# A two-layer bidirectional GRU ranker: the two halves of the batch run half a layer apart

**Profile.** One profiled execution on the slowest core, in us unless ns is written; L12 is line 12 of the kernel. 1 busy time (PEld: TensorE's weight loads), 2 busy tenths in 40 slices (PEclk: granted clock), 3 DMA queues, 4 the chain that ended last, 5 costly groups with the idle time before them and its releaser, 6 DMA issues.

```text
span 1149.3 us, 14181 instructions
## 1 busy us (share of the span) xinstructions
PE 985.6 (86%) x4995; PEld 442.1 (38%) x5010; DVE 658.2 (57%) x1102; ACT 453.2 (39%) x658; POOL 428.5 (37%) x399
## 2 busy tenths in 40 slices
PE   1777777776689997598999987899799999999996
PEld 0222222222223322133222221222277777777773
DVE  4333243343346775477998999988874434434341
ACT  0333244342245553254755564466641212121222
POOL 6777777777777777403000049500000000000000
PEclk9988799887889999799999999999999999999998
DMA  5999997779998999924322332333312121212110
GB/s 103 71 105 71 69 96 105 77 100 61 58 85 135 102 90 86 88 70 141 124 99 105 110 110 74 110 111 110 115 35 78 39 78 39 78 39 78 39 44 0
DMA packets 35419, 95.55 MB, mean 83 GB/s; under 512 B 11630, under 2 KB 14762, under 8 KB 35372
## 3 DMA queue, kind: packets, MB, share of 16 engines
q0 software_dynamic: 11520, 23.62, 33.2%
q1 hardware_dynamic: 23852, 71.28, 18.0%
HBM read 78.88 MB, written 15.86 MB: 82 GB/s over the span
## 4 chain that ended last, share of the span: by engine, by line
PE 56%; POOL 18%; DMA 9%; issue 9%; DVE 5%; ACT 2%; DVEq 0%; SPq 0%; ACTq 0%
PE ps L623 20%; POOL work L381 18%; PE ps L483 11%; DMA layer_h_T<-h 6%; PE ps L509 6%; PE ps L518 5%; PE ps L487 5%; PE ps L653 4%; DMA work<-in_emb_item,ids_ok 3%; PE ps L629 2%; DVE work L950 1%; DVE work L942 1%; DVE work L955 1%; PE ps L492 1%; DVE h L960 1%
## 5 line engine op out<-in xcount | busy, mean ns | idle before, releaser
L381 POOL DMA_INDIRECT work<-in_emb_item,ids_ok x312 | 310.9, 996 | 99.5 <-issue 94.2
L509 PE MATMUL ps<-h,wh 64*64 64x512 f32 x960 | 137.9, 625 | 35.1 <-DVE h L960 35.1
L483 PE MATMUL ps<-work,wx 128*64 128x512 f32 x608 | 152.4, 623 | 0.6 <-ACT XH L769 0.6
L942 DVE SCALAR_TENSOR_TENSOR work<-ps,bhh,XH 128x512 f32<-128x512 f32 x60 | 44.9, 749 | 157.5 <-PE ps L518 157.5
L623 PE MATMUL ps<-x_hi,w_lo 128*128 128x512 f32 x330 | 131.2, 398 | 2.1 <-DVE w_lo L1064 2.1
L623 PE MATMUL ps<-x_hi,w_hi 128*128 128x512 f32 x330 | 129.1, 391 | 0.0
L623 PE MATMUL ps<-x_lo,w_hi 128*128 128x512 f32 x330 | 129.1, 391 | 0.0
L518 PE MATMUL ps<-h,wh 64*64 64x512 f32 x480 | 125.7, 602 | 0.0
L468 PE MATMUL ps<-ident,work 128*128 128x128 f32 x240 | 47.4, 330 | 88.6 <-DMA work<-in_emb_item,ids_ok 75.0
L840 ACT ACTIVATE h<-ps,b 128x512 f32<-128x512 f32 x30 | 20.5, 688 | 185.3 <-PE ps L629 150.7
L948 DVE TENSOR_TENSOR work<-work,ps 128x512 f32<-128x512 f32 x120 | 82.3, 685 | 3.8
(11 more groups left out here) (180 smaller groups left out, 1497.9 us busy)
## 6 DMA issues: line engine op xcount, KB each, us to landing
work<-layer_h_T SPq DMA_DIRECT2D x60, 512.0 KB, 4.0
layer_h_T<-h SPq DMA_DIRECT2D x60, 256.0 KB, 8.5
w1r<-in_w SPq DMA_DIRECT2D x16, 960.0 KB, 4.8
work<-in_emb_item,ids_ok POOLq DMA_INDIRECT x312, 8.4
act_rows<-small_ids SPq DMA_DIRECT2D x30, 128.0 KB, 7.5
w2r<-in_w SPq DMA_DIRECT2D x17, 128.0 KB, 2.2
E<-in_emb_item,ids_ok POOLq DMA_INDIRECT x32
wx<-in_wih SPq DMA_DIRECT2D x2, 192.0 KB
```

Of the source, the lines that this page charges most:

```text
L381: pool.indirect_dma_start(dst, None, table, bass.IndirectOffsetOnAxis(ap=idx.bitcast(U32), axis=0)).then_inc(done, 16)
L483: nc.tensor.matmul(ps_rz[bank][rows, c, :], wx[l][:, f, gate, :], x[f][:, cols], start=True, stop=False, skip_group_check=True)
L509: last = nc.tensor.matmul(ps_rz[bank][rows, c, :], wh[l][f * H:(f + 1) * H, 0, gate * H:(gate + 1) * H], h[f * H:(f + 1) * H, old, c, :], ...
L942: V.scalar_tensor_tensor(t_buf[:, c, :], ps_hn(c, own), bhh[:, l, 2:3], r[l][:, c, :], ALU.add, ALU.mult)\
```

**Old kernel.**

| what | us |
|---|---|
| median of 3 runs (1146.2 to 1150.01) | 1148.26 |
| the profiled execution's own time; its span | 1151.28; 1149.3 |
| busy over the span: PE, DVE, ACT, POOL | 985.6, 658.2, 453.2, 428.5 |
| PE busy in 60 to 150; granted clock | 69.18 of 90; 0.83 |
| PE busy in 350 to 390; granted clock | 40.00 of 40; 1.00 |
| PE busy in 450 to 480; granted clock | 20.59 of 30; 0.86 |
| VectorE's waits for stores of h in 395 to 485, 5 times | 32.9 |
| first issue of a store of h | 53.1 |
| last wait of the chain of waits for a gather of the session: start, length | 305.39, 17.86 |
| items on the chain start every (700 to 720, GpSimd normalising) | 6.53 |
| last item of the GRU on the chain; first long dense product | 821.42; 833.70 |

**Task.**

```python
sess = concat([emb_item[past_interactions_sess], emb_act[past_actions_sess]], axis=2)   # 1024 x 30 x 256
sess = bigru_layer(sess, ...)        # H = 64 in each direction
sess = bigru_layer(sess, ...)        # its x at step t: forward h[t] and backward h[t] of the layer before
pooled_sess = max(sess, axis=1)
# one step of one direction:
r = sigmoid(x @ Wr + h @ Ur + b); z = sigmoid(x @ Wz + h @ Uz + b)
n = tanh(x @ Wn + bn + r * (h @ Un + cn))
h = (1 - z) * n + z * h
# then: 15 features of 128 (item, pooled past items, price, city, ..., their products, pooled_sess),
x = batchnorm(concat(features)); y = relu(x @ w1.T + b1)            # 1920 -> 1852
y = batchnorm(concat([cont, y, sums of features, ...])); y = relu(y @ w2.T + b2)
out = sigmoid(y @ wout + bout)
```

**Change tried.** In the diff the first loop over ORDER is TensorE's, the second ScalarE's, and cell is VectorE's. The items come in another order: chunk 0's first half of layer 0 alone; its second half in turn with chunk 1's first half; chunk 0's layer 1 first half in turn with chunk 1's second half; and so on, until chunk 1's second half of layer 1 runs alone. Gathers come by chunk. h has four slots per chunk and is stored two steps at a time, in rows of 4 KB; layer 1's x is loaded in four DMAs per item, issued by ScalarE two steps ahead. The groups of layer 0's transposes and the feature transposes share one PSUM bank, which ScalarE empties; the features are spread over items of layer 1, and GpSimd gathers the past items there.

```diff
+ORDER = [(0, 0, S) for S in range(HALF)]
+for k in range(HALF):
+    ORDER += [(0, 0, HALF + k), (0, 1, k)]
+for k in range(HALF):
+    ORDER += [(1, 0, k), (0, 1, HALF + k)]
+for k in range(HALF):
+    ORDER += [(1, 0, HALF + k), (1, 1, k)]
+ORDER += [(1, 1, HALF + k) for k in range(HALF)]
+AT = {item: q for q, item in enumerate(ORDER)}
+ALONE = AT[1, 1, HALF]
...
+PAST_ISSUED = (None, 4, 5, 7, 8, 10, 11, 12, 14, 15)
...
-    h0_dram = nc.dram_tensor("layer0_h_T", (T, P, B), F32, kind="Internal").ap()
+    h0_dram = nc.dram_tensor("layer0_h_T", (C, 2, PAIRS, H, 2, CW), F32, kind="Internal").ap()
...
-            h = gb("h", [P, 2, C, CW])
+            h = gb("h", [P, C, 4, CW])
...
-            def store_h(S, to):
-
-                sp.wait_ge(s_h, 2 * S + 4)
-                sp.dma_start(h0_dram[S, 0:H, :], h[0:H, to].rearrange("p c b -> p (c b)")).then_inc(s_hs[1 - to], 16)
-                sp.dma_start(h0_dram[T - 1 - S, H:P, :], h[H:P, to].rearrange("p c b -> p (c b)"))\
-                    .then_inc(s_hs[1 - to], 16)
+            def store_pair(c, p):
+
+                sp.wait_ge(s_h[c], 2 * p + 2)
+                for f in range(2):
+                    sp.dma_start(h0_dram[c, f, p].rearrange("r s b -> r (s b)"),
+                                 h[f * H:(f + 1) * H, c, p % 2 * 2:p % 2 * 2 + 2].rearrange("r s b -> r (s b)"))\
+                        .then_inc(s_hs[c][p % 2], 16)
...
+            for i in range(C * PAIRS):
+                c, j = i // PAIRS, i % PAIRS
+                for f in range(2):
+                    if i >= 4:
+                        pool.wait_ge(s_t, (i - 4) * 2 + f + 1)
+                    for b in range(4):
+                        gather(ring[:, i % 4, f, b, :], col(2 * j + f)[:, 4 * c + b:4 * c + b + 1], d["emb_item"],
+                               s_gath[i % 4][f])
...
+            for q, (l, c, S) in enumerate(ORDER):
+                ahead = None
+                if l == 0 and S < HALF and (c == 0 or S == 0):
+                    for f in range(2):
+                        transpose_quarter(c, S, f)
+                elif l == 0 and c == 0 and S > HALF:
+                    ahead = S - HALF
+                    transpose_quarter(1, ahead, 0)
...
+                else:
+                    pe.wait_ge(s_xs[c][S % 2], 64 * (S // 2 + 1))
+                    x_product(q, [xs[:, c, S % 2, f, :] for f in range(2)])
+                if ahead is not None:
+                    transpose_quarter(1, ahead, 1)
+                if q in JOB_AT:
+                    feature_job(JOB_AT[q])
+                if q in SUM_AT:
+                    row_sums(SUM_AT[q])
+                h_product(q)
...
+            def load_x(c, S):
+
+                dst, done = xs[:, c, S % 2], s_xs[c][S % 2]
+                for f, step in ((0, S), (1, T - 1 - S)):
+                    other_step = T - 1 - step
+                    if step == T - 1 - S and S < 2:
+                        act.dma_start(dst[0:H, f], h[0:H, c, step % 4]).then_inc(done, 16)
+                    else:
+                        act.dma_start(dst[0:H, f], h0_dram[c, 0, step // 2, :, step % 2]).then_inc(done, 16)
+                    if other_step == T - 1 - S and S < 2:
+                        act.dma_start(dst[H:P, f], h[H:P, c, other_step % 4]).then_inc(done, 16)
+                    else:
+                        act.dma_start(dst[H:P, f], h0_dram[c, 1, other_step // 2, :, other_step % 2])\
+                            .then_inc(done, 16)
...
+            for q, (l, c, S) in enumerate(ORDER):
+                if l == 0 and S < HALF and (c == 0 or S == 0):
+                    for f in range(2):
+                        evacuate(c, S, f)
+                elif l == 0 and c == 0 and S > HALF:
+                    for f in range(2):
+                        evacuate(1, S - HALF, f)
+                if q in JOB_AT:
...
+                    evacuate_feature(JOB_AT[q])
+                gates(q)
+                if q and ORDER[q - 1][0] == 0 and ORDER[q - 1][2] == T - 1:
+                    c1 = ORDER[q - 1][1]
+                    act.wait_ge(s_h[c1], T)
+                    act.wait_ge(s_hs[c1][0], 224)
+                    act.wait_ge(s_hs[c1][1], 224)
+                    for k in range(2):
+                        load_x(c1, k)
+                if l == 1 and S + 2 < T:
+                    act.wait_ge(s_px[c], T + S + 1)
...
+                    load_x(c, S + 2)
+                if q in SQUARE_AT:
+                    square(*SQUARE_AT[q])
+                new(q)
...
+            def cell(q):
...
+                V.scalar_tensor_tensor(r[:, c, :], ps[:, PS_HN, :], bhh[:, l, 2:3], r[:, c, :], ALU.add, ALU.mult)\
                     .then_inc(s_t1, 1)
...
+                V.tensor_tensor(r[:, c, :], r[:, c, :], ps_xn(q), ALU.add).then_inc(s_t2[c], 1)
...
+                V.tensor_tensor(zh[:, c, :], z[:, c, :], old, ALU.mult).then_inc(s_zh[c], 1)
+                while_tanh(q)
...
+                if 4 <= M < T + 4:
+                    dve.wait_ge(s_hs[c][M // 2 % 2], 32 * (M // 4))
+                V.tensor_tensor(h[:, c, M % 4, :], zh[:, c, :], n[:, c, :], ALU.subtract).then_inc(s_h[c], 1)
```

More of the change, by code:

```diff
@@ L45 @@
 SUMMED = 6
-SUMS_FROM = 2 * T + 13
+SUMS_FROM = 21
 ROWS = 128
@@ L143, in rec_kernel, with pair_x @@
         y = sb("y", [1, B])[:]
[L145 to L164, removed]
+        sb("space", [P, SPACE])
+        feat_oh = sb("feat_oh", [ROWS, B], BF16)
+        def pair_x(c, j):
+            slot = j if c == 0 else HALF - j
+            tile = E[:, slot].rearrange("p t e -> p (t e)") if slot < 2 else XH[:, HALF - slot, :]
+            return [tile[:, f * CW:(f + 1) * CW] for f in range(2)]
+        n = r
         squares = [E[:, k].rearrange("p t e -> p (t e)") for k in range(6)]
-        t_buf = work[:, 12 * B:13 * B].rearrange("p (c b) -> p c b", c=C)
-        zh = work[:, 13 * B:14 * B].rearrange("p (c b) -> p c b", c=C)
         small_i = w1r[0:SMALL, 0, 0:8, :].rearrange("p a b -> p (a b)").bitcast(I32)
@@ L324, in _ @@
                         .then_inc(s_parts, 16)
-            load_actions(2)
+            load_actions(0, 1)
+            for g in range(2):
+                load_actions(1, g)
             sp.wait_ge(s_embp, 1)
@@ L331, in _ @@
             for k in range(NS):
-                sp.dma_start(feat_rows[32 * k:32 * k + 32, :], small_dram[2 * T + k].partition_broadcast(32))\
-                    .then_inc(s_frow, 16)
+                for c in range(C):
+                    sp.dma_start(feat_rows[32 * k:32 * k + 32, c * CW:(c + 1) * CW],
+                                 small_dram[c, 2 * T + k].partition_broadcast(32)).then_inc(s_frow, 16)
             sp.dma_start(w2r[:, 2], d["w2"][:, MT]).then_inc(s_w2[2], 16)
[L336 to L359, removed]
+            for q, (l, c, S) in enumerate(ORDER):
+                if l == 0 and S % 4 == 3 and S + 5 < T:
+                    sp.wait_ge(s_oh[c], S + 1)
+                    load_actions(c, S // 4 + 2)
+                if q and ORDER[q - 1][0] == 0:
+                    _, c1, S1 = ORDER[q - 1]
+                    if S1 % 2:
+                        store_pair(c1, S1 // 2)
+                if q == AT[1, 0, HALF + 1]:
+                    for m in range(2):
+                        sp.dma_start(w1r[:, m], d["w1"][m]).then_inc(s_w1[m], 16)
+                        sp.dma_start(w2r[:, m], d["w2"][:, m]).then_inc(s_w2[m], 16)
+                if q == AT[1, 0, HALF + 5]:
+                    sp.wait_ge(s_c2, 1)
+                    sp.dma_start(other[R_CONT:R_CONT + N_CONT, :], d["cont_T"]).then_inc(s_oth, 16)
+                    sp.dma_start(other[R_CONT2:R_CONT2 + N_CONT, :], d["cont_T"]).then_inc(s_oth, 16)
+                    sp.dma_start(other[R_NEIGH:R_NEIGH + N_NEIGH, :], d["neigh_T"]).then_inc(s_oth, 16)
+                    sp.dma_start(wout[:], d["wout"]).then_inc(s_oth, 16)
+                    sp.dma_start(bout[:], d["bout"]).then_inc(s_oth, 16)
@@ L393, in past_column, with feature @@
+            def feature(slot, column, table):
+                for b in range(BT):
+                    gather(E[:, slot, b, :], col(column)[:, b:b + 1], d[table], s_fgath[slot])
             def past_column(k):
+                pool.wait_ge(s_px[0], T + PAST_ISSUED[k])
+                pool.wait_ge(s_t, QUARTERS)
                 if k > 4:
-                    pool.wait_ge(s_fpool, k - 3)
+                    pool.wait_ge(s_fpool, k - 4)
                 for b in range(BT):
-                    gather(ring[:, k % 4 // 2, k % 2, b, :], col(T + k)[:, b:b + 1], d["emb_item"], s_fring[k % 4])
@@ L420, in _ @@
+            pool.wait_ge(s_px[1], HALF + 1)
+            feature(G_LAST, T + NPAST + G_LAST, "emb_item")
+            pool.wait_ge(s_px[0], T)
+            feature(G_ITEM, T + NPAST + G_ITEM, "emb_item")
+            for k in range(1, NPAST):
+                past_column(k)
             G = nc.gpsimd
@@ L457, in _, with transpose_quarter, feature_job @@
```

(128 more changed lines are left out.)

481 lines of the change are left out of this document (173 added, 308 removed).

**Outcome.** Run time went up by 0.75%.

The changed kernel took 1157.37 us (median of 20 runs, 1154.35 to 1161.78), the kernel before 1149.93 us in the same comparison: a ratio of 1.0075, 95% interval 1.0057 to 1.0093. So the change made it 0.75% slower.

A forecast was written before the change was run, and what follows sets the result against it. Before the change, gathers were taken to bound the kernel until about 324 us, then TensorE. Stretches ending near 195, 368, 530, 685 and 812 us, plus a dense part of about 323, gave 1135; predicted 1136 us, range 1114 to 1168.

The forecast's parts named there:

- start of the first item: Start of the kernel's first item, with chunk 0's first half alone: near 35 us.
- chunk 0's first half of layer 0 alone: First stretch: 15 items at about 10.7 us, paced by gathers (10.5 us) and an equally long chain; ends near 195.
- its second half beside chunk 1's first: Second stretch, both chunks in the first layer: 15 x (2 x 4.99 + 2 x 0.79) = 173 us, to 368.
- chunk 0 in layer 1 beside chunk 1's second half, first loads of x included: Third stretch: 15 x (4.99 + 4.60) = 144 us, 8 for feature transposes, 10 for first loads of x; to 530.
- both chunks in layer 1: Fourth stretch: 30 x 4.60 = 138 us, about 17 us for features, row sums and a crowded ScalarE; to 685.
- chunk 1's last half alone: Last stretch: 15 x 7.1 = 107 us, some 20 us for GpSimd's normalisation and the statistics; to 812.
- dense part: After the last half alone, from 812 us: stays at about 323 us, to 1135.
- The three stretches with both chunks at work: Between the two ends: 173 us, then 144 + 8 + 10, then 138 + about 17; from 195 to 685 us.
- The pitch: Where TensorE paces the kernel: an item every 4.99 us in the first layer, every 4.60 us in the second.
- ScalarE's issues: Last half alone: four loads at 0.333 us between gates and tanh push tanh back by about 1.1 us per item.
- the strongest way to the slower side: ScalarE's issues cost 0.6 us each and late x stops TensorE: last 60 items about 0.7 us longer each, near 1178 us.
- The store stall: Stall on stores of h near 450 us before the change: should shrink with four slots of h per chunk.

**Why the prediction was wrong.**

**The outcome.** The forecast was 1136 us against a kernel before of 1148.26, faster with a chance of 0.62. It was 0.75% slower: 1157.37 against 1149.93 us. The range, 1114 to 1168, held the time; the direction was wrong. Term by term, against the profiled execution:

| term of the sum (us) | forecast | measured |
|---|---|---|
| start of the first item | 35 | 37.8 |
| chunk 0's first half of layer 0 alone | 160 | 168.6 |
| its second half beside chunk 1's first | 173 | 181.3 |
| chunk 0 in layer 1 beside chunk 1's second half, first loads of x included | 162 | 159.8 |
| both chunks in layer 1 | 155 | 174.2 |
| chunk 1's last half alone | 127 | 112.7 |
| dense part | 323 | 324.4 |
| sum | 1135 | 1158.8 |

(The wait at the first change of layer lies at the end of the third row, that at the second in the fifth.) The four stretches before the last came out 34 us long in all, and the last 14 us short. That the range held is in part luck: without the second error the time would have lain outside it.

**The main cause.** What the new order won was paid back by two things. First, while chunk 0 runs its first 15 items alone, TensorE idles 2.39 and 0.69 us in every item and then runs at 1.2 GHz, half of its 2.4: the granted clock was 0.79 from 60 to 200 us, the products of x took up to 3.68 us in place of 1.94, and an item (206.4 - 37.8) / 15 = 11.24 us. With needless products put into the idle time the clock was 0.99, an item took 9.35 us, the stretch 142.5 us in place of 168.6, and the whole kernel 0.9878 of the time before. Second, the loads of x: without them the 90 items of the middle took 482.2 us in place of 515.3. The loss lay at both changes of layer and at one load near 522 us. With the same loads issued by SyncE and not by ScalarE the kernel took 0.991 of the time before. With both edits it took 0.9774, 1122.5 us of span in place of 1158.8; either one alone turns slower into faster. The kernel before had a clock of 0.83 in its own first stretch; whether the filling would speed it up too was not run.

**The stretch of chunk 0 alone, forecast from 35 to 195 us at 10.7 an item: the step that failed first.** It ran from 37.8 to 206.4. The prediction took the pace of the gathers, 8 x 1.32 = 10.5 us, called the chain through transposes, copies and gates as long, and had nothing for a slower clock. All three were off: at full clock an item took 9.35 us, so neither the chain nor the gathers need more, and half clock made 11.24 of it. The profile had shown the sign: the clock was 0.83 from 60 to 150 us in the kernel before, where TensorE was busy 69.18 of 90 us. The Trainium skill, "TensorE: Matmul & The Clock Gate", section "HAM oscillation — how this bites in real kernels", describes a loop whose waits throttle the array again in each round, with the half rate of 1.2 GHz. The clock of 0.79 and the 3.68 us agree with such a loop, but its waits are longer ones for a DMA; here waits of 2.39 and 0.69 us behind ScalarE's copies were enough.

**The three stretches with both chunks at work, forecast 173 us, then 144 + 8 + 10, then 138 + 17: the step that was missed by most.** The pitch was right: from 223 us on an item comes every 5.58 and 5.73 us with transposes, 4.99 and 4.59 without, and TensorE is fully busy. But the sum has the first loads of x once, 10 us at the first change of layer, and nothing for the second, chunk 1's; there lies most of the 19 us by which the third of these stretches ran over (without loads of x it took 157.5 us). TensorE waited 7.0 us near 381, 4.2 near 522 and 12.2 near 553 us, with half clock behind each. All loads together cost 33.1 us, 31.0 of them at these three places. Issuing them from SyncE gave back 2.7 at the first change and 5.9 near 522. At the second it gave back 4.1, but there the loads of the dense weights moved behind x as well, and holding back these alone gave 3.8.

**ScalarE's issues, put at 0.333 us each from SyncE's loads before, and at 0.6 us in the strongest way to the slower side.** They took 0.57 to 0.62 in the median, so the strongest way to the slower side had the price. But neither had the place. Where one chunk runs alone, where I had added 1.1 us to each item, they cost next to nothing: items took 6.11 us, 0.15 over the 5.96 read from the trace before, since the issues go out while the sigmoids run. Nor did a late tanh cost much where both chunks run: near 435 us two issues of 2.49 and 1.81 us kept ScalarE idle for 4.69 us, and the two items took 0.7 us more. They cost where TensorE was about to need x: the 2.7 us at the first change of layer and the 5.9 near 522 us. At the second change twelve stand in a row and take 9 us, yet the first item there waits for four alone, issued 9.4 us before it could begin; loads of x taken straight from h, which only the changes of layer have, took 9.6 us to land in the median and 6.2 with the weights held back, where those from HBM took 2.8 over the whole kernel. The Trainium skill, "DMA: Bandwidth & Descriptors", section "Issuing engines are not separate DMA queues", calls the time to start a DMA usually small beside the DMA itself. Here one issue of 0.6 us is about a fifth of the 2.8 us that pass from issue to landing in the median, which agrees; but an item has four on one queue, 2.4 us.

**The last stretch, forecast 15 x 7.1 + 20 = 127 us.** It took less, from 721.7 us to the start of its last item 106.6 us, and about 113 with that item's 6.1, since the issues put at 1.1 us an item cost 0.15. Four items took 9.8 to 13.2 us beside the statistics and GpSimd's normalisation, the rest 7.0 at most. With the normalisation held back all items behind the statistics took 6.1 to 6.3 us, and the stretch 18 us less. The Trainium skill, "SBUF — State Buffer", section "SBUF: two separate sides", says that a VectorE operation with two operands in SBUF and a GpSimd operation take a shared pair of ports in turn; the maximum that took 2.82 us in place of 0.68 agrees.

**The store stall.** Forecast to shrink with four slots of h; VectorE's waits for stores, 32.9 us from 395 to 485 us before, are gone: the trace of the changed kernel shows no such wait. The dense part stayed as forecast: 330.5 us from the last item's start, 1149.3 - 821.42 = 327.9 before.

**Open.** Near 522 us TensorE waited until 526.67 for x whose last load had been issued by 510.9 us, 15.7 us before; why it landed so late was not settled. When SyncE issued the same loads, some took as long, up to 14.9 us, but the four were out 6.6 us after the start of the products two items of that chunk before, and not 9.0, and the wait was gone. Nor was it tried what, beside the weights, makes loads land late at the changes of layer.

**What to carry to other kernels.**

Overlapping two chains by an offset leaves a stretch of one chain alone at either end; price an item there by its serial chain, and TensorE's part in it at the half clock that its idle time may bring, not by rows from a full stretch. Loads moved to a busy engine's queue go out behind that engine's work, and a single issue can take four times the median (2.49 us here); price them where a late load is waited for, not where they overlap other work. At every change of layer the first loads need as much lead as all later ones, and a sum needs a term for each. When two edits undo a loss one by one, run them together once and compare the stretches: here each gain stayed beside the other. And look for what else a moved instruction changes: loads that moved to another queue put the weights' loads behind them.

**What the runs showed that was not expected.**

- Added work made the kernel faster: two and a half products per item in a stretch of TensorE with idle times of 2.39 and 0.69 us took the stretch from 168.6 to 142.5 us, and 20.8 us off the span.
- An issue of a load of 64 rows of 2 KB took 0.45 to 2.49 us on ScalarE and up to 3.11 on SyncE, where loads of 128 rows of 4 KB had taken 0.333 in the median and at most 1.14 on SyncE before.
- Issues on ScalarE's queue overlapped the sigmoids that stood ahead of them: four issues and three activations fitted into the time of the chain, 6.11 us an item.
- The loads from h at the two changes of layer took 9.6 us to land in the median, 6.2 with the weights' loads held back, where the loads of x from HBM took 2.8 over the whole kernel.
